# Probability floors split between POOL and DVE, q and k rows copied inside SBUF, gate products in two steps, in a one-core transformer block

### Which function is being tuned?

```python
h = _layernorm(x) * (1 + ca) + sa
scores = einsum('bhqd,bhkd->bhqk', q, k) * SCALE + rel * alibi_slopes
scores = where(causal_mask, -inf, scores)
attn = maximum(softmax(scores), 1e-10)          # the floor
x = x + ga * (einsum('bhqk,bhkd->bhqd', attn, v) @ out_w.T + out_b)
h = _layernorm(x) * (1 + cb) + sb
for each expert:                                # top 2 of 8 per token
    h1 = base1 + h @ A1.T @ B1.T * 2
    h3 = base3 + h @ A3.T @ B3.T * 2
    act = silu(h1) * h3                         # the gate product
    out += we * (act @ w2.T + act @ A2.T @ B2.T * 2)
x = x + gb * out
```

### Which lines change?

The floor of a group's first 1536 columns, those with masked blocks, goes from DVE to POOL (`floor_d`), behind the group's selects; the other 2048 columns, which only odd steps have, stay on DVE. The rows of QA and KA are copied straight from `qk_p` in SBUF, one transfer for each of the six rows of q and of k; the scratch tensor and its writes are gone, and `hi`, which overwrites `qk_p`, waits for the step before to have landed. Each of the two gate products of a tile (DVE) becomes two steps with a semaphore between them, so that other work of DVE may be planned between them. The planner's aims, costs and shifts are set anew.

```diff
-    Q_DMAS = sum(many for _, many, _ in Q_RUNS)
+    PARTS_Q = [part for _, many, part in Q_RUNS for _ in range(many)]
+    PARTS_K = [part for _, many in K_RUNS for part in range(many)]
...
-    FLOORS = ([(0, 1536, 2)], [(0, 1536, 2), (1536, 3584, 6)])
+    MASKED_COLS, ALL_COLS = 1536, 3584
...
-    def nth_floor(s, g, part):
-        per = [len(f) for f in FLOORS]
-        return upto(s, [NG * n for n in per]) + g * per[s % 2] + part + 1
+    def nth_floor(s, g):
+
+        return NG * (s // 2) + (g + 1 if s % 2 else 0)
...
-        FIRST, PACE_A, FIRST_F, PACE_F, AHEAD = 23.8, (14.0, 25.2), 76.0, 9.72, 23.6
-        SHIFT = dict(down_t=11, share=10, p2=-4, h1T=8, down_o=12, lse=2, hi=-4, xhat2=-1, max=-1, pickT=5, h2=1, lora0=1, u=4, lcopy=-4, log=2, v=4, v_sb=-4, x1=-1, pick=-1, gw1=2, split=16, um1=2, lora1=-4, qk=-2, exp2=-9, h2T=4, g1=-2, t1=-4, att=-4, t0=-4, weigh=8)
+        FIRST, PACE_A, FIRST_F, PACE_F, AHEAD = 27.6, (14.0, 25.2), 76.0, 10.02, 22.9
+        SHIFT = dict(down_t=15, share=10, p2=-4, h1T=8, down_o=12, lse=2, hi=-4, xhat2=-1, max=-1, pickT=4, h2=1, lora0=1, u=4, lcopy=-4, log=2, v=4, v_sb=-3, x1=-1, pick=-1, gw1=2, split=22, um1=2, lora1=-3, exp2=-9, h2T=4, g1=-2, t1=-4, att=-4, t0=-4, weigh=-10, lrow=1, pickWT=-8, xhat1=-1, floor=1, result=-1, lset=-8, pickw=-4)
...
-                step("act", "hi", s, n, cost=0.75, aim=ahead + n, after=[("qk", s, n), s and ("write", s - 1, n)])
+                step("act", "hi", s, n, cost=0.75, aim=ahead + n, after=[("qk", s, n), s and ("regroup", s - 1, n), s == 1 and ("regroup_k", n)])
                 step("dve", "split", s, n, cost=1.8, aim=ahead + n, after=[("hi", s, n)], gives=("qk", s, n))
-                step("sp", "write", s, n, cost=1.1, aim=ahead + n, after=[("split", s, n), s > 1 and ("regroup", s - 2, n)], lag=5.0)
                 if s == 0:
-                    step("act", "regroup_k", n, cost=1.5, aim=ahead + n, after=[("write", s, n)], lag=3.0)
-                step("sp", "regroup", s, n, cost=3.2 if s == 0 else 4.2, aim=ahead + n, after=[("write", s, n), s > 1 and ("p2", s - 2, N2[u] * (n + 1) // 2 - 1)], lag=4.0)
+                    step("act", "regroup_k", n, cost=3.0, aim=ahead + n, after=[("split", s, n)], lag=3.0)
+                step("sp", "regroup", s, n, cost=3.0 if s == 0 else 6.0, aim=ahead + n, after=[("split", s, n), s > 1 and ("p2", s - 2, N2[u] * (n + 1) // 2 - 1)], lag=3.0)
...
-                        step("pool", "mask", s, g, part, cost=1.3, aim=aim, after=[("exp2", s, i)])
-                    for part, (c0, c1, at) in enumerate(FLOORS[u]):
-                        if at == i % G2[u]:
-                            step("dve", "floor", s, g, part, cost=0.58e-3 * (c1 - c0) + 0.05, aim=aim, after=[("exp2", s, i), at == 2 and ("mask", s, g, 1)])
+                        step("pool", "mask", s, g, part, cost=0.62, aim=aim, after=[("exp2", s, i)])
+                    if i % G2[u] == 2:
+                        step("pool", "floor_d", s, g, cost=1.8, aim=aim, after=[("mask", s, g, 1)])
+                    if i % G2[u] == 6:
+                        step("dve", "floor", s, g, cost=1.15, aim=aim, after=[("exp2", s, i)])
                     if i % G2[u] == G2[u] - 1:
-                        step("pe", "pv", s, g, cost=1.7 if u else 1.1, aim=aim, after=[("floor", s, g, len(FLOORS[u]) - 1), ("vsuf", b)], take=g % 2 == 0)
+                        step("pe", "pv", s, g, cost=1.7 if u else 1.1, aim=aim, after=[("floor_d", s, g), u and ("floor", s, g), ("vsuf", b)], take=g % 2 == 0)
...
-                step("dve", "g0", n, cost=0.72, aim=aim, after=[("t0", n), n >= NTURN and ("down_t", n - NTURN), n >= NTURN and ("gw1", n - NTURN)])
+                step("dve", "s0", n, cost=0.37, aim=aim, after=[("t0", n)])
+                step("dve", "g0", n, cost=0.36, aim=aim, after=[("s0", n), n >= NTURN and ("down_t", n - NTURN), n >= NTURN and ("gw1", n - NTURN)])
                 step("pe", "lora1", n, cost=0.86 if full else 0.5, aim=aim + 1, after=[("g0", n), ("um1", s)])
                 step("act", "t1", n, cost=0.27, aim=aim + 1, after=[("lora1", n), n and ("g1", n - 1)])
-                step("dve", "g1", n, cost=0.72, aim=aim + 1, after=[("t1", n)], gives=("base", n))
+                step("dve", "s1", n, cost=0.37, aim=aim + 1, after=[("t1", n)])
+                step("dve", "g1", n, cost=0.36, aim=aim + 1, after=[("s1", n)], gives=("base", n))
...
-        scratch = nc.dram_tensor("qk_scratch", (NQK, 2, 3, P, HS), BF16, kind="Internal").ap()
...
-            for row, many in K_RUNS:
-                queue.dma_start(KA[row * DH:(row + many) * DH, keys_of(s // 2, s % 2), n * HK:(n + 1) * HK, :],
-                                scratch[KT + n, s % 2, 0:many].rearrange("c (d h) q -> (c d) h q", d=DH)).then_inc(sem[f"{landed}_{n}"], 16)
+            for row, part in enumerate(PARTS_K):
+                queue.dma_start(KA[row * DH:(row + 1) * DH, keys_of(s // 2, s % 2), n * HK:(n + 1) * HK, :],
+                                qk_p[:, KT + n, part, :]).then_inc(sem[f"{landed}_{n}"], 16)
...
-                elif kind == "write":
+                elif kind == "regroup":
                     s, n = key
                     need("qk_split", 2 * s + n + 1)
-                    need(f"rows_landed_{n}", rows_landed(s - 2))
-                    for t in PAIRS[n]:
-                        sp.dma_start(scratch[t, s % 2].rearrange("c p q -> p c q"), qk_p[:, t]).then_inc(sem[f"parts_out_{n}"], 16)
-                elif kind == "regroup":
-                    s, n = key
-                    heads = slice(n * HK, (n + 1) * HK)
-                    sp.wait_ge(sem[f"parts_out_{n}"], 32 * (s + 1))
                     if s > 1:
                         need("p2_ps", nth2(s - 2, N2[s % 2] * (n + 1) // 2 - 1))
-                    for row, many, part in Q_RUNS:
-                        for i in range(many):
-                            sp.dma_start(QA[(row + i) * DH:(row + i + 1) * DH, s % 2, heads, :],
-                                         scratch[n, s % 2, part].rearrange("(d h) q -> d h q", d=DH)).then_inc(sem[f"rows_landed_{n}"], 16)
+                    for row, part in enumerate(PARTS_Q):
+                        sp.dma_start(QA[row * DH:(row + 1) * DH, s % 2, n * HK:(n + 1) * HK, :],
+                                     qk_p[:, n, part, :]).then_inc(sem[f"rows_landed_{n}"], 16)
                     if s > 0:
                         rows_of_keys(sp, s, n, "rows_landed")
...
+                elif kind == "floor_d":
+                    s, g = key
+                    need("masked", 2 * (NG * s + g + 1))
+                    some = prob_of(s, g)[:, 0:MASKED_COLS]
+                    ts(some, some, PROB_FLOOR, None, ALU.max).then_inc(sem["floored_d"], 1)
...
-                    need(f"parts_out_{n}", 32 * s)
+                    need(f"rows_landed_{n}", rows_landed(s - 1))
+                    if s == 1:
+                        need(f"first_keys_landed_{n}", 16 * len(PARTS_K))
...
-                    act.wait_ge(sem[f"parts_out_{n}"], 32)
+                    need("qk_split", n + 1)
...
-                    s, g, part = key
-                    c0, c1, at = FLOORS[s % 2][part]
-                    need("p2_exp", nth2(s, G2[s % 2] * g + at))
-                    if at == 2:
-                        need("masked", 2 * (NG * s + g + 1))
-                    some = prob_of(s, g)[:, c0:c1]
+                    s, g = key
+                    need("p2_exp", nth2(s, G2[s % 2] * (g + 1) - 1))
+                    some = prob_of(s, g)[:, MASKED_COLS:ALL_COLS]
                     ts(some, some, PROB_FLOOR, None, ALU.max).then_inc(sem["floored"], 1)
...
+                elif kind in ("s0", "s1"):
+                    s, f, m, turn = of_step(*key)
+                    n, = key
+                    slot, m0 = int(kind == "s1"), 0 if f < NF else FT
+                    need(f"tanh{slot}", n + 1)
+                    stt(out=sil[m0:m0 + m, slot, :], in0=sil[0:m, slot, :], scalar=1.0, in1=bank_of("base", n)[0:m, 0:HS], op0=ALU.add,
+                        op1=ALU.mult).then_inc(sem[f"sig{slot}"], 1)
                 elif kind in ("g0", "g1"):
                     s, f, m, turn = of_step(*key)
                     n, = key
                     slot, dst = (0, act1) if kind == "g0" else (1, act2)
                     m0 = 0 if f < NF else FT
-                    need(f"tanh{slot}", n + 1)
-                    hidden = bank_of("base", n)
-                    linked(stt(out=sil[m0:m0 + m, slot, :], in0=sil[0:m, slot, :], scalar=1.0, in1=hidden[0:m, 0:HS], op0=ALU.add, op1=ALU.mult))
+                    need(f"sig{slot}", n + 1)
                     need("down_t_ps", n - NTURN + 1)
                     need("gsum_ready", n - NTURN + 1)
+                    hidden = bank_of("base", n)
                     h3 = hidden[:, HS:2 * HS] if f < NF else hidden[FT:2 * FT, 0:HS]
```

(13 more changed lines are left out.)

### Where does the old version spend its time?

The page is one execution under the profiler, slowest core; times in us unless marked ns, Lnnn a source line. Parts: engine busy times, 40 slices in busy tenths (PEclk is TensorE's granted clock), DMA queues, the critical chain, the costliest instruction groups (busy, mean ns, idle before and its releaser), DMA issues.

```text
span 558.7 us, 10970 instructions
## 1 busy us (share of the span) xinstructions
PE 508.8 (91%) x3632; PEld 387.9 (69%) x3632; DVE 420.7 (75%) x1317; ACT 308.5 (55%) x932; POOL 284.7 (51%) x544
## 2 busy tenths in 40 slices
PE   3975986979999999999998899999999999999996
PEld 2742454867777776777776677766777788788883
DVE  6599688977899699799879995888874763834633
ACT  2259885239378487766885578476583521212210
POOL 8545535344466365664665347374535434434543
PEclk9975587999999999999999899999999999999999
DMA  8675900420230015024000231400000000000000
GB/s 243 170 189 105 291 18 0 117 57 1 83 90 21 2 31 142 1 63 129 3 1 3 88 103 35 139 2 2 21 3 3 1 19 1 1 20 0 8 13 20
DMA packets 29626, 31.24 MB, mean 56 GB/s; under 512 B 6017, under 2 KB 25217, under 8 KB 29569
## 3 DMA queue, kind: packets, MB, share of 16 engines
q1 hardware_dynamic: 27840, 27.59, 17.5%
q0 software_dynamic: 1440, 2.16, 1.4%
q10 hardware_dynamic: 288, 0.79, 0.6%
HBM read 21.81 MB, written 8.39 MB: 54 GB/s over the span
## 4 chain that ended last, share of the span: by engine, by line
PE 49%; DVE 31%; ACT 12%; issue 4%; DMA 1%; POOL 1%; SPq 1%; POOLq 0%; DVEq 0%; ACTq 0%
PE ps L1175 9%; PE ps L1162 8%; ACT ps L689 6%; PE ps L1091 5%; DVE ps L870 5%; PE ps L1195 4%; ACT prob L711 4%; PE ps L1025 4%; DVE prob L880 3%; PE ps L1187 2%; PE ps L1188 2%; PE ps L1107 2%; PE ps L1070 2%; DVE act L949 2%; DVE sil L945 2%
## 5 line engine op out<-in xcount | busy, mean ns | idle before, releaser
L689 ACT ACTIVATE ps<-ps,shift 128x256 f32<-128x256 f32 (+3 forms) x256 | 129.4, 523 | 42.8 <-DVE shift L870 42.6
L870 DVE CUSTOM_DVE_ANT_0 ps<-ps,masks 128x256 f32<-128x256 f32 (+3 forms) x256 | 118.8, 517 | 21.5 <-PE ps L1054 16.8
L711 ACT ACTIVATE prob<-ps 128x512 f32<-128x512 f32 x160 | 83.6, 626 | 11.2 <-PE ps L1070 11.1
L1175 PE MATMUL ps<-um,b 128*128 128x256 f32 x320 | 83.9, 386 | 4.0 <-DVE act L949 3.7
L1162 PE MATMUL ps<-h2T,w 128*128 128x256 f32 x352 | 84.6, 381 | 0.2
L945 DVE SCALAR_TENSOR_TENSOR sil<-sil,ps 128x256 f32<-128x256 f32 (+1 forms) x96 | 40.1, 418 | 59.4 <-ACT sil L760 34.5
L1162 PEld LDWEIGHTS ps<-h2T,w 128*128 128x128 f32 x352 | 64.9, 190 | 9.3 <-issue 0.4
L636 POOL TENSOR_TENSOR gsum<-act,pickWT 128x256 f32<-128x256 f32 (+1 forms) x48 | 38.7, 807 | 63.1 <-DVE act L949 63.1
L1175 PEld LDWEIGHTS ps<-um,b 128*128 128x128 f32 x320 | 57.5, 190 | 15.8 <-DVE act L949 4.7
L610 POOL TENSOR_SCALAR_AFFINE_SELECT prob<-prob 128x512 f32<-128x512 f32 x64 | 47.8, 767 | 39.9 <-ACT prob L711 39.9
L629 POOL TENSOR_TENSOR gw<-act,pickWT 128x256 f32<-128x256 f32 (+1 forms) x48 | 36.2, 754 | 53.8 <-DVE act L949 50.6
(11 more groups left out here) (150 smaller groups left out, 914.0 us busy)
## 6 DMA issues: line engine op xcount, KB each, us to landing
qk_scratch<-qk_p SPq DMA_DIRECT2D x32, 192.0 KB, 2.3
QA<-qk_scratch SPq DMA_DIRECT2D x96, 64.0 KB, 2.3
KA<-qk_scratch SPq DMA_DIRECT2D x14, 192.0 KB, 2.9
result<-xs SPq DMA_DIRECT2D x8, 256.0 KB, 2.2
KA<-qk_scratch SPq DMA_DIRECT2D x14, 128.0 KB, 3.0
xs<-in_x SPq DMA_DIRECT2D x1, 1536.0 KB, 8.2
w<-in_w13T SPq DMA_DIRECT2D x1, 1408.0 KB, 6.3
prob<-in_wmod POOLq DMA_DIRECT2D x1, 1024.0 KB, 10.9
```

The lines of the kernel that those rows point to most:

```text
L689: last = activation(scores, scores, ACT.Exp, scale=-1.0, bias=shift[:, s % 2, h, blk % 2:blk % 2 + 1], accum_out=zsum[:, s % 2, h, blk % 2 ...
L711: activation(prob_of(s, g)[:, at * 512:(at + 1) * 512], bank_of("p2", s, i), ACT.Exp).then_inc(sem["p2_exp"], 1)
L870: last = nc.vector.tensor_tensor_reduce(out=scores, in0=scores, in1=qmask[:, S - wide:S], scale=-1.0, scalar=3.3e38, op0=ALU.add, op1=ALU. ...
L1175: last = mm(dst[:, j * HS:(j + 1) * HS], b13[:, c0 + j * P:c0 + (j + 1) * P], um[:, s % 2, 2 * slot + j, :], start=False, stop=True, skip_ ...
```

### How fast was the old version?

| | before |
|---|---|
| device time, median of 3 | 560.41 us |
| profiled execution, its own time | 560.54 us |
| its span in the profile | 558.7 us |
| PE busy | 508.8 us (91%) |
| DVE busy | 420.7 us (75%) |
| ACT busy | 308.5 us (55%) |
| POOL busy | 284.7 us (51%) |
| chain that ended last | PE 49%, DVE 31%, ACT 12%, issue 4% |

### What was expected?

PE was taken as the bound from 120 us on, with time to gain only before that; 560.4 - 3 (direct copies) - 2.5 (floors to 120 us) - 0.5 (later floors) - 0 (gates) = 554.4 us, range 549 to 561.

### Faster or slower?

The edit cost 13.5% of the run time.

The kernel after the change took 636.14 us (median of four, 633.9 to 636.78) against 560.29 us before: a ratio of 1.1345, 95% interval 1.1331 to 1.1359, so 76 us slower. The profiled execution took 636.78 us by its own time, its span is 635.0 us.

The account below looks back on a forecast made before the run.

Parts of the forecast that it names:

- What POOL's floor costs: On POOL: 1536 columns estimated at 2.3 us from a 512-column select's 0.77 us; 32 of them 74 us.
- Where it lies: In even steps, ahead of the product with V: some 1.3 us later than DVE's floor, but two groups in flight.
- That PE's full queue absorbs it: From 120 us on, PE busy 97 to 98%: the change can only shift work earlier; earlier gains should reach the end.
- The direct copies, 3 us faster: At the start: first scores wait 3.6 us for KA rows through HBM; one of two hops falls away, saving 3 us.
- The floors taken off DVE, 3 us: Six floors, 5.7 us of DVE between 60 and 120 us: 2.5 us gained; later floors about 0.5 us.
- The gate products in two steps, zero: Gate products on DVE: two steps add no work and little idle time falls away, so zero.
- The way to end slower: POOL's floors and ACT's wait on `qk_p` cost PE 0.15 us in 32 groups, start's gain halved: 563.7 us; slower 0.14.

### Why was the prediction wrong?

The main cause is the floor on POOL. Put alone into the kernel before, it took 630.8 us against 560.4, 70 of the 76 us that were lost; put back on DVE in the changed kernel, 577.3 us against 636.1. And its duration is what counts, since half the columns, with each engine's order unchanged, gave back 66 us for 62 us less of POOL.

- **What POOL's floor costs.** This is the term that was mis-sized. The prediction said 2.3 us for 1536 columns, scaled from POOL's select, 0.77 us for 512. It took 4.08 us, 2.66 ns a column, where the select takes 1.24 (637 ns, median, for 512), and where DVE takes 0.67. The term was too small by 1.8 us a floor, 58 us of POOL in all. The trace of the kernel before had a nearer row, POOL's scaling of `wqkv`, a tensor_scalar of 512 columns:

```profile
L546 POOL TENSOR_SCALAR wqkv<-wqkv 128x512 f32<-128x512 f32 x1 | 1.6, 1554 | 0.1
```

That is 3.0 ns a column, and by it the floor would have been 4.7 us. Another operation's rate was used where the same operation's row stood in the trace.

- **Where it lies.** This step failed too, and it made the size matter: that two groups are in flight was taken to hide the later product with V. PE stood waiting for the floor 17 times, 32.7 us in all. In an even step a group's way is exponentials, two selects, floor, product with V, and the next group but one waits for its buffer. POOL needs 1.3 us for the selects and 4.1 for the floor, 5.4 us a group, plus the feed-forward products between. Two groups in flight hide a delay only while the engine that they share has time to spare. In one such half, from 202.1 to 213 us, POOL had no gap over 0.2 us. Over the 100 us from 200 on it was busy only 69%, and that said nothing of this row.
- **That PE's full queue absorbs it.** From 120 us on PE was busy 97 to 98%, read as: only PE's work counts. But every engine follows a fixed order: where PE stood before a product with V for POOL's floor, the feed-forward matmuls behind it stood too. So they did not fill the gap: attention ended 69 us later (last exponential at 439 us, then at 508), the stretch behind it stayed about as long (119 us, then 127), and PE stood idle 25 us of 180 where it had stood idle 5. The granted clock was 0.94 and 0.96 in these stretches where it had been 1.00, and the same matmuls took 18 us longer in all.
- **What the floor does to DVE.** This the prediction left out altogether: it took DVE to be relieved. DVE was rid of 33.0 us of floors and got 54.7 us of being held, as its instructions on SBUF that meet POOL's floor last until it is nearly through (3.58 us instead of 0.69 in one meeting). With the floors back on DVE it was busy less, 417.7 us against 442.4. With the floor cut into four instructions, the same order of work and POOL 18 us busier, DVE was busy 48 us less and the kernel 4.6 us faster. By an estimate from this run and the one with half the columns, the longer row on POOL is the greater part of the 66 us, about 48, and DVE being held the smaller, about 18; the division supposes that time goes in proportion to busy time, which no run shows.
- **The direct copies, 3 us faster.** Wrong in sign: alone they took 575.7 us, 15 us more. The scores' wait for keys did fall in the changed kernel, from 3.6 to 0.5 us, yet the first exponential came at 41.3 us instead of 38.9. With the direct copies alone a packet carried 456 bytes on average instead of 882, the same 0.79 MB of key rows took an estimated 121 us of the DMA engines' time instead of 58, and ACT waited 15.7 us for rows to land before it could overwrite their source, where it had waited 6.4 us for the writes to scratch. The second pass began 6 us later and ended 14 us later; what makes the later part stays open. The prediction took the rest of the start as unchanged; it named ACT's wait only in its way to end slower, where the start lost half its gain, 1.5 us.
- **The floors taken off DVE, 3 us.** No run shows a gain of it; with the holding counted, DVE had more to do than before, 442.4 us against 420.7.
- **The gate products in two steps, zero.** No run has them alone. Two kernels with the floors on DVE, the direct copies and the same aims differ by 8.5 us (584.2 and 575.7): the slower has the two steps and also other planned costs of selects and floors. Whether the two steps cost anything stays open.
- **The way to end slower.** It had the mechanism, POOL's floors ahead of the products with V, and 0.15 us of PE a group, 4.8 us. Measured alone it was 70.4 / 32 = 2.2 us a group, fifteen times that. It was built on the floor of 2.3 us and left DVE's holding out.

### What carries over to other kernels?

Before moving work to another engine, look in the trace for that very operation on that engine, however small its row; a select's rate says nothing on a tensor_scalar's. Then walk one group through the new order of the engine in the stretch where it is fullest, and count what stands in a row ahead of the product that frees the buffer: a share of 51% over the whole span said nothing of a stretch of 11 us in which POOL, with the floors added, had no gap over 0.2 us. An instruction moved to POOL can also be charged to DVE, whose work on SBUF waits for it (54.7 us here); cut in four, it cost DVE 48 us less, POOL 18 us more, and the kernel was 4.6 us faster. A transfer is counted by its runs as well as by its hops, and a staging copy that falls away also takes with it the early release of its source.

### What did the runs show of the hardware?

- A tensor_scalar with one fp32 input in SBUF took 4.08 us for 128x1536 on POOL (medians of three kernels 4.076 to 4.079) and 2.13 us for 128x768; from the two, 2.54 ns a column and 0.18 us besides. An affine_select of 128x512 took 0.637 us. On this engine the select, which also compares positions, costs less than half as much a column. The Trainium skill, "GPSIMD Engine Reference", 3.1, gives about 2.6 cycles an element for a two-input operation and, as the best case of a loop, about 1.8 at 1.2 GHz. Its section 4.1 says of GpSimd's elementwise work: "1-input is roughly line-rate". The floor has one input; it took 2.66 ns a column, an estimated 3.2 cycles at the page's 1.2 GHz, and four times what DVE took for the same columns (4137 against 1033 ns). The trace does not agree with line rate.
- DVE's instructions on SBUF alone were held for up to the time of POOL's floor, even one on four elements a partition (a cast, 4.60 us at the longest, 0.56 before); the group with one input in PSUM was not (a mean of 418 ns before, 419 after).
- Copies from SBUF to SBUF of 64 KB in rows of 512 bytes took 5.5 and 6.5 us (medians) to land when 30 of them were issued from 22 to 40 us, and 2.4 us over the whole execution; and SP's queue needed 0.60 us to issue each (median), against 0.42 for the same 64 KB read from HBM.
